# Perceiver layer on one core: the context statistics of a pair are finished half a pair later, and two semaphores become one

## The chip, the cores and the metric

The kernel is one program on one core of a Trainium2 chip. The metric is device time in microseconds (us) of one execution. The engines are named as the profile names them: PE is TensorE, PEld its weight loads, ACT ScalarE, DVE VectorE, POOL GpSimd, and SP SyncE, which here only issues DMAs.

## The reference

A perceiver layer: cross attention of 128 latent rows to 12544 context rows, then self attention over the latents, then a linear layer with values rounded to fp8. Nearly all the work is the cross attention, and the change touches that part only.

```python
x = x + _L0_xattn_ref(_layernorm(x, axis=-1), ctx_1024, ...)   # D = 256, 16 heads of 64
...
ctx = layernorm(context, ln_c_w, ln_c_b)      # (v - mu) * rsqrt(var + 1e-5) * w + b, per context row
q = (lat @ Wq);  kv = ctx @ Wkv;  k, v = jnp.split(kv, 2, axis=-1)
attn = jnp.clip(jnp.einsum('bhnd,bhsd->bhns', q, k) * D ** (-0.5), -11.0, 11.0)
out = jnp.einsum('bhns,bhsd->bhnd', softmax(attn), v)
return out @ Wo + bo
```

## The kernel before

The 12544 context rows are 98 tiles of 128 rows, taken as 49 pairs. The program goes over all pairs twice (`PASSES = 2`), once for each half of the 16 heads. A pass is pair 0, then a hardware loop over pairs 1 to 40 that is unrolled by four (`LOOPED = 40`, `UNROLL = 4`), then pairs 41 to 48 written out. Each engine has its own instruction list; `passes(engine, pair)` runs the engine's `pair(p, i, phase)`, and inside it `b` is 0 and then 1 for the two tiles of the pair. The order of an engine's instructions is the order in the source; engines meet only through semaphores. `gp = p * PAIRS + i` numbers the pairs over both passes, `g = 2 * gp + b` the tiles.

What happens to one tile in a pass:

1. PE computes `values` for the next tile (6 matmuls of 512 columns, `mm3`, L456 to L458) and its `scores` in two halves (12 matmuls), then `weighted_sum` of this tile (8 matmuls of 256 columns, L495). `weighted_sum` waits for `s_plo` and `s_vlo`. All operands are split into a high and a low part.
2. ACT makes the high part of the probabilities (`p_high`, L802), the high part of the next tile's values (`v_high`, L788) and its two exponentials (`exps`, L795). At the end of `b == 0` it also makes `d_hi` (L857), the high part of the context columns of pair `gp + 2`; it waits for `s_row` first. ACT's next instruction after it is `p_high` of tile `b == 1`.
3. DVE clips the exponentials (`clip`, L964), adds the denominators (`add_den`, L977), makes the low part of the probabilities (`p_low`, L968) and of the values (`v_low`, L953). At the start of `b == 0` it computes `difference` (L958) for pair `gp + 3`, and at the start of `b == 1` `d_low` (L948) for pair `gp + 2`, which waits for `d_hi`.

The context's LayerNorm is folded into the weights, which needs for each context row 1/sigma (`c_rstd`, the scale of L788, L795 and L953) and sigma itself. Sigma of a pair must stand as a row in partition 0 of `diff`, which is the operand of `d_hi` and `d_low`. Only pass 0 computes these statistics; pass 1 reads `rstd_all` and `sig_all` back. In pass 0, pair `gp` makes those of pair `gp + 3`, through this chain:

- DVE, in `b == 0`: two `bn_stats` (L937), two `bn_aggr` (L940), and `ctx_veps` (L944, signals `s_cvar`).
- POOL, `ctx_rstd` (L402 to L407): three powers, in the order `sig_all` (L405), `c_rstd` (L406), `rstd_all` (L407).
- SP, `pair` (L358 to L364): it waits for the sigma of pair `gp + 3`, then `sigma_row` (L311 to L314) issues two DMAs, each of which gathers 128 numbers of `sig_all` into half of the row. Behind them in SP's queue stand `load_rows` and `load_columns` of the next pair.
- ACT, in the next pair: `d_hi` (L857), once both DMAs have landed; then DVE's `d_low` (L948) in `b == 1` of that pair.

`c_veps` has two buffers, so `ctx_veps` must come after the powers of two pairs earlier. This is what the waits for `s_crstd` in front of it are for.

Pairs 41 to 44 of pass 0 carry extra work, the folding of the second half of the weights (`KEY_STEPS`, `QK_STEPS`, `VALUE_STEPS`).

Of the kernel before, what the change touches and what calls it, by code (L numbers as in the profile page):

```python
# [6 lines left out]
ALU = mybir.AluOpType  # L7
# [16 lines left out]
def perceiver_layer(  # L24
# [5 lines left out]
    PAIRS = ctx.shape[0]  # L30
# [24 lines left out]
    with ExitStack() as stack:  # L55
# [3 lines left out]
        def sem(name):  # L59
            return stack.enter_context(nc.semaphore(name))  # L60
# [48 lines left out]
        neg_half, half_pow = sb("neg_half", [P, 2]), sb("half_pow", [P, 2])  # L109
# [12 lines left out]
        c_veps = [sb(f"c_veps{s}", [P, 2]) for s in range(2)]  # L122
        rstd_all, sig_all = (sb(n, [P, TILES]) for n in ("rstd_all", "sig_all"))
# [59 lines left out]
        s_cst = sem("ctx_stats_ready")  # L183
        s_cag = sem("ctx_mean_var_ready")
        s_cvar = sem("ctx_variances_ready")
        s_sig = sem("ctx_sigma_stored")
        s_crstd = sem("ctx_rstd_stored")
        s_diff = sem("ctxT_differences_ready")
        s_row = [sem(f"sigma_row{s}_loaded") for s in range(2)]
        s_sigp = sem("first_sigma_row_computed")  # L190
# [86 lines left out]
        def step_of(p, i, b):  # L277

            return 2 * (i - LOOPED - 1) + b if isinstance(i, int) and i > LOOPED else -1
# [7 lines left out]
        def stored(p, i, ahead):  # L287

            if isinstance(i, int) and i + ahead >= PAIRS:
                p, i = p + 1, i - PAIRS  # L290
            return 2 * (i + ahead + 1) if p == 0 else 2 * PAIRS + i + ahead + 1

        def landed(p, i, phase, ahead, n):

# [4 lines left out]
        @block.sync  # L299
        def _(sp):  # L300
            def load_rows(gp_slot, i):
                pick = bass.ds(i, 1)
                sp.dma_start(x_pair[gp_slot][:, :, :], ctx[pick, :, :, :].rearrange("i s b d -> (i s) b d"))\
                  .then_inc(s_xin[gp_slot], 16)

            def load_columns(gp_slot, i):
                pick = bass.ds(i, 1)
                sp.dma_start(t_pair[gp_slot], ctxT[pick, :, :, :].rearrange("i s k q -> (i s) k q"))\
                  .then_inc(s_tin[gp_slot], 16)

            def sigma_row(gp_slot, i):  # L311
                for b in range(2):
                    sp.dma_start(diff[gp_slot][0:1, 0, b * P:(b + 1) * P], sig_all[:, bass.ds(2 * i + b, 1)],
                                 allow_slow_non_contiguous=True).then_inc(s_row[gp_slot], 16)  # L314

            sp.dma_start(x_sb[:, :], x_rows).then_inc(s_x, 16)
            sp.dma_start(x_pair[0][:, :, :], ctx[0, :, :, :]).then_inc(s_xin[0], 16)
            sp.dma_start(t_pair[0], ctxT[0, :, :, :]).then_inc(s_tin[0], 16)
            sp.dma_start(wq[:, 0, :, :], Wq[:, 0, :, :]).then_inc(s_wq[0], 16)
            load_rows(1, 1)  # L320
            load_columns(1, 1)
            sp.dma_start(wkv[:, 1, 0, :, :], Wv[:, 0, :, :]).then_inc(s_wv[0], 16)
            sp.dma_start(wq[:, 1, :, :], Wq[:, 1, :, :]).then_inc(s_wq[1], 16)
            for n in range(2, SLOTS):
                load_rows(n, n)
                load_columns(n, n)
            for n in range(1, 3):
                sp.wait_ge(s_sig, n + 1)
                sp.wait_ge(s_diff, n + 1)
                sigma_row(n % 2, n)  # L330
            sp.dma_start(wkv[:, 0, 1, :, :], Wk[:, 1, :, :]).then_inc(s_wk[1], 16)
            sp.dma_start(wkv[:, 1, 1, :, :], Wv[:, 1, :, :]).then_inc(s_wv[1], 16)

            def late(dst, src):
                sp.dma_start(dst, src, allow_slow_non_contiguous=True).then_inc(s_late, 16)

            scale_all = bass.AP(f_scale.tensor, 0, [[0, P], [1, 1]])
            bias_all = bass.AP(f_bias.tensor, 0, [[0, P], [1, D]])
            late_loads = [(bo_row[:, :], row(bo))]
            for n, (w, a, b_) in enumerate(((aWq, aAq, aBq), (aWk, aAk, aBk), (aWv, aAv, aBv), (aWo, aAo, aBo))):  # L340
                late_loads += [(aw[n][:, :, :], rows(w)), (aa[n], a), (abT[n][:, :], b_.rearrange("d r -> r d"))]
            late_loads += [(abv_row[:, :], row(abv)), (abo_row[:, :], row(abo)),
                           (f_bytes[:, :, :], rows(f_weight.bitcast(U8))), (f_ws[:, :], scale_all), (f_b[:, :], bias_all)]
            assert 16 * len(late_loads) == LATE

            def pair(p, i, phase):
                gp = p * PAIRS + i
                static = isinstance(i, int)
                ended = static and p == PASSES - 1
                if not (ended and i + 4 >= PAIRS):  # L350
                    over = static and i + 4 >= PAIRS
                    ni = i + 4 - PAIRS if over else i + 4
                    if p == 0 and not over:
                        sp.wait_ge(s_cst, 2 * gp + 2)
                        load_rows(slot(p, phase, 4, SLOTS), ni)
                    sp.wait_ge(s_diff, gp + 1)
                    load_columns(slot(p, phase, 4, SLOTS), ni)
                if not (ended and i + 3 >= PAIRS):  # L358
                    over = static and i + 3 >= PAIRS
                    ni = i + 3 - PAIRS if over else i + 3  # L360
                    if p == 0 and not over:
                        sp.wait_ge(s_sig, gp + 4)
                    sp.wait_ge(s_diff, gp + 4)
                    sigma_row(slot(p, phase, 3, 2), ni)  # L364
                if static and p == 0 and i > LOOPED:
                    at = (i - LOOPED - 1) * 3
                    for dst, src in late_loads[at:at + 3]:
                        late(dst, src)
                if static and p == 1 and i == 0:
                    sp.wait_ge(s_wkEp, 2 * PASSES)  # L370
                    sp.wait_ge(s_wvp, KD * PASSES)
                    for half in range(2):
                        sp.dma_start(wo2[half * DH:(half + 1) * DH, :, :], Wo).then_inc(s_wo, 16)

            assert (PAIRS - LOOPED - 1) * 3 >= len(late_loads)
            passes(sp, pair)


            sp.wait_ge(s_out, 16)
# [3 lines left out]
        def _(pool):  # L383
# [18 lines left out]
            def ctx_rstd(gp, s, s4, i):  # L402
                pool.wait_ge(s_cvar, gp + 1)
                pair_cols = bass.ds(2 * i, 2)
                pool.tensor_tensor(sig_all[:, pair_cols], c_veps[s][:, :], half_pow[:, :], ALU.pow).then_inc(s_sig, 1)  # L405
                pool.tensor_tensor(c_rstd[s4][:, :], c_veps[s][:, :], neg_half[:, :], ALU.pow).then_inc(s_crstd, 1)  # L406
                pool.tensor_tensor(rstd_all[:, pair_cols], c_veps[s][:, :], neg_half[:, :], ALU.pow).then_inc(s_crstd, 1)  # L407

# [44 lines left out]
        def _(pe):  # L453
# [91 lines left out]
            pe.wait_ge(s_latT, KD)  # L545
            for c in range(CH):
                q_heads(0, CHUNK_M[c], Q_BANK[c])
            pe.wait_ge(s_sig, 1)
            for b in range(2):
                ins = pe.matmul(LAT_BANK[0:1, b * P:(b + 1) * P], sig_all[:, b:b + 1], ident[:, :], start=True, stop=True)  # L550
            ins.then_inc(s_sigp, 1)
# [364 lines left out]
        def _(dve):  # L916
# [25 lines left out]
            def ctx_veps(gp, s):  # L942
                dve.wait_ge(s_cag, 2 * gp + 2)
                dve.tensor_scalar(c_veps[s][:, :], c_mv[s][:, :, 1], EPS, None, ALU.add).then_inc(s_cvar, 1)  # L944
# [17 lines left out]
            def clip(g, b):  # L962
                dve.wait_ge(s_exp, CH * g + CH)
                dve.tensor_scalar(ex[b][:, :, :], ex[b][:, :, :], EXP_LO, EXP_HI, ALU.max, ALU.min).then_inc(s_clip, 1)  # L964
# [77 lines left out]
            def pair(p, i, phase):  # L1042
                gp = p * PAIRS + i
# [3 lines left out]
                new_stats = p == 0 and not (static and i + 3 >= PAIRS)  # L1047
                s3, s3_4 = slot(p, phase, 3, 2), slot(p, phase, 3, SLOTS)
                for b in range(2):
                    g = 2 * gp + b  # L1050
                    more1 = not (ended and over and b == 1)
# [10 lines left out]
                    p_low(g, b)  # L1062
                    if b == 1 and more1:
                        dve.wait_ge(s_crstd, stored(p, i, 1))
                    if more1:
                        v_low(g + 1, s4, 1 - b)
                    if b == 0 and new_stats:
                        ctx_stats(gp + 3, landed(p, i, phase, 3, SLOTS), s3_4, 0)
                        ctx_stats(gp + 3, landed(p, i, phase, 3, SLOTS), s3_4, 1)
                    if b == 0 and new_stats:  # L1070
                        dve.wait_ge(s_cst, 2 * gp + 8)
                        dve.wait_ge(s_crstd, stored(p, i, 1))
                    if more1:
                        clip(g + 1, 1 - b)
                    if b == 0 and new_stats:
                        ctx_aggr(s3, 0)
                        ctx_aggr(s3, 1)
                        ctx_veps(gp + 3, s3)
                    extra = step_of(p, i, b)
                    if p == 0 and extra in QK_STEPS:  # L1080
                        n = extra - QK_STEPS[0]
# [153 lines left out]
```

## Time and profile before

| | |
|---|---|
| three runs | 1102.31, 1104.02, 1105.48 us; median 1104.02 |
| the profiled execution | 1105.48 us, of which the profile's span covers 1103.7 us |
| granted PE clock, mean | 0.981 of full speed |
| busy in the span | PE 1076.9, PEld 906.3, DVE 924.3, ACT 665.1, POOL 183.7 us |

All traces come from the one profiled execution. A time in a trace counts from the start of its span. A timeline has a line for each instruction, or for a few equal ones in a row (x2, x8), with start, duration, engine, source line and what is written and read; in brackets at the end stands how long the engine was idle before it and who ended that. Instructions of one engine overlap a little: the next one starts some 0.08 us before the recorded end of DVE's instruction, so the distance from start to start is what counts in a sum.

### The profile page before, as it was taken

The numbers are of one execution on the slowest core, as the hardware profiler recorded it, in microseconds if no ns is written. First come the engines' busy times: TensorE is split into PE (matmuls) and PEld (weight loads), VectorE is DVE, ScalarE is ACT, GpSimd is POOL, SyncE is SP. The second block draws the span as 40 slices with busy tenths as digits, with TensorE's granted clock in tenths as the row PEclk, the third lists the DMA queues.
The fourth block names the chain that finished last, engine by engine and source line by source line (L and its number), as shares of the span: only waits on it lengthen the run. The fifth ranks groups of instructions, "written<-read, shape, count | busy, mean of one in ns | idle before, by whom it ended". The sixth has DMA issues, their size and how long they took to land.

```text
span 1103.7 us, 18091 instructions
## 1 busy us (share of the span) xinstructions
PE 1076.9 (98%) x5452; PEld 906.3 (82%) x5452; DVE 924.3 (84%) x1307; ACT 665.1 (60%) x929; POOL 183.7 (17%) x214
## 2 busy tenths in 40 slices
PE   8999999999999999999999999999999999889887
PEld 6888888888888888878888888888888888778754
DVE  4999999999999999778888888888888888876763
ACT  4666666666666666556666666666666666545511
POOL 3323323332332233111000000000000000000000
PEclk9999999999999999999999999999999999989976
DMA  4322122212212221242421111111111111110000
GB/s 177 111 73 71 48 71 71 63 56 71 71 56 63 71 71 48 68 73 61 91 59 43 43 29 43 43 37 34 43 43 29 43 43 43 29 30 1 1 1 6
DMA packets 60527, 58.65 MB, mean 53 GB/s; under 512 B 39347, under 2 KB 40790, under 8 KB 60374
## 3 DMA queue, kind: packets, MB, share of 16 engines
q1 hardware_dynamic: 60070, 57.67, 18.6%
q10 hardware_dynamic: 432, 0.66, 0.2%
q8 instruction: 14, 0.23, 0.1%
q14 instruction: 11, 0.09, 0.0%
HBM read 58.07 MB, written 0.13 MB: 53 GB/s over the span
## 4 chain that ended last, share of the span: by engine, by line
PE 93%; DVE 4%; issue 3%; ACT 0%; POOL 0%; POOLq 0%; DVEq 0%; ACTq 0%
PE wide L456 24%; PE wide L457 24%; PE wide L458 24%; PE wide L495 17%; DVE rden L1103 1%; PE wide L642 1%; DVE ph L968 1%; PE wide L503 1%; PE wide L510 1%; PE wide L525 0%; DVE den_all L977 0%; PE wide L531 0%; PE wide L518 0%; PE wide L635 0%; DVE osum L1099 0%
## 5 line engine op out<-in xcount | busy, mean ns | idle before, releaser
L795 ACT ACTIVATE ex<-wide,c_rstd 128x512 f32<-128x512 f32 x392 | 270.6, 690 | 245.8 <-PE wide L458 245.8
L456 PE MATMUL wide<-qk_hi,d_hi 128*128 128x512 f32 x784 | 305.7, 390 | 0.0
L458 PE MATMUL wide<-qk_hi,d_lo 128*128 128x512 f32 x784 | 305.4, 390 | 0.0
L457 PE MATMUL wide<-qk_lo,d_hi 128*128 128x512 f32 x784 | 305.3, 389 | 0.0
L802 ACT CAST ph<-ex 128x1024 fp32r<-128x1024 f32 x196 | 206.7, 1054 | 107.3 <-DVE ex L964 107.3
L968 DVE TENSOR_TENSOR ph<-ex,ph 128x1024 fp32r<-128x1024 f32 x196 | 238.8, 1219 | 1.8 <-ACT ph L802 1.8
L964 DVE TENSOR_SCALAR ex<-ex 128x1024 f32<-128x1024 f32 x196 | 136.2, 695 | 124.2 <-ACT ex L795 124.1
L495 PEld LDWEIGHTS wide<-ph,vhl 128*128 128x128 f32 x1568 | 214.4, 192 | 29.2 <-DVE ph L968 13.7
L977 DVE TENSOR_TENSOR den_all<-den_all,ex 128x1024 f32<-128x1024 f32 x194 | 236.5, 1219 | 0.2
L495 PE MATMUL wide<-ph,vhl 128*128 128x256 f32 x1568 | 222.6, 285 | 9.3 <-DVE ph L968 9.1
L456 PEld LDWEIGHTS wide<-qk_hi,d_hi 128*128 128x128 f32 x784 | 147.4, 188 | 31.9 <-DVE qk_lo L982 0.3
L457 PEld LDWEIGHTS wide<-qk_lo,d_hi 128*128 128x128 f32 x784 | 147.4, 188 | 30.7
L458 PEld LDWEIGHTS wide<-qk_hi,d_lo 128*128 128x128 f32 x784 | 147.3, 188 | 30.7
L456 PE MATMUL wide<-wv_hi,d_hi 128*128 128x512 f32 x392 | 158.9, 405 | 1.7 <-DVE vhl L953 1.7
L457 PE MATMUL wide<-wv_lo,d_hi 128*128 128x512 f32 x392 | 155.2, 396 | 0.0
L458 PE MATMUL wide<-wv_hi,d_lo 128*128 128x512 f32 x392 | 153.1, 391 | 0.0
L953 DVE SCALAR_TENSOR_TENSOR vhl<-wide,c_rstd,vhl 128x512 fp32r<-128x512 f32 x196 | 146.1, 745 | 4.1 <-ACT vhl L788 4.1
L788 ACT ACTIVATE vhl<-wide,c_rstd 128x512 fp32r<-128x512 f32 x196 | 133.5, 681 | 12.2 <-PE wide L458 11.8
L411 POOL COPY c_rstd<-rstd_all 128x2 f32 (+1 forms) x49 | 26.5, 540 | 470.9 <-ACT ex L795 442.6
L405 POOL TENSOR_TENSOR sig_all<-c_veps,half_pow 128x2 f32 (+1 forms) x49 | 46.3, 946 | 348.7 <-DVE c_veps L944 348.7
L458 PEld LDWEIGHTS wide<-wv_hi,d_lo 128*128 128x128 f32 x392 | 74.0, 189 | 17.1
L456 PEld LDWEIGHTS wide<-wv_hi,d_hi 128*128 128x128 f32 x392 | 74.8, 191 | 13.3 <-issue 3.4
(158 smaller groups left out, 651.2 us busy)
## 6 DMA issues: line engine op xcount, KB each, us to landing
t_all<-in_ctxT_dram SPq DMA_DIRECT2D x98, 384.0 KB, 3.1
x_pair<-in_ctx_dram SPq DMA_DIRECT2D x49, 256.0 KB, 2.7
diff<-sig_all SPq DMA_DIRECT2D x194, 0.5 KB, 1.9
wkv<-in_Wo_dram SPq DMA_DIRECT2D x2, 1024.0 KB, 10.1
wq<-in_Wq_dram SPq DMA_DIRECT2D x2, 512.0 KB, 7.6
wkv<-in_Wv_dram SPq DMA_DIRECT2D x2, 512.0 KB, 6.3
wkv<-in_Wk_dram ACTq DMA_DIRECT2D x1, 512.0 KB, 4.7
wkv<-in_Wk_dram SPq DMA_DIRECT2D x1, 512.0 KB, 3.5
```

What stands on the lines that cost most here:

```text
L405: pool.tensor_tensor(sig_all[:, pair_cols], c_veps[s][:, :], half_pow[:, :], ALU.pow).then_inc(s_sig, 1)
L456: pe.matmul(dst, hi, mhi, start=start, stop=False)
L457: pe.matmul(dst, hi, mlo, start=False, stop=False)
L458: return pe.matmul(dst, lo, mhi, start=False, stop=stop)
L495: ins = pe.matmul(acc[m][:, a, :, :], vhl[b][:, 2 * m + a, :, :].rearrange("p n d -> p (n d)"), ph[b][:, at, :, :], start=start and a == 0 ...
L788: act.activation(vhl[b][:, :, 0, :], v_bank[:, :].rearrange("p (h d) -> p h d", h=HP), ACT.Identity, scale=c_rstd[s4][:, b:b + 1]).then_in ...
L795: act.activation(ex[b][:, c * HC:(c + 1) * HC, :], sc_bank[c][:, :].rearrange("p (h q) -> p h q", h=HC), ACT.Exp, scale=c_rstd[s4][:, b:b ...
L802: act.copy(ph[b][:, :, 0, :], ex[b][:, :, :]).then_inc(s_phi, 1)
L953: dve.scalar_tensor_tensor(vhl[b][:, :, 1, :], v_bank[:, :].rearrange("p (h d) -> p h d", h=HP), c_rstd[s4][:, b:b + 1], vhl[b][:, :, 0, : ...
L964: dve.tensor_scalar(ex[b][:, :, :], ex[b][:, :, :], EXP_LO, EXP_HI, ALU.max, ALU.min).then_inc(s_clip, 1)
L968: dve.tensor_tensor(ph[b][:, :, 1, :], ex[b][:, :, :], ph[b][:, :, 0, :].bitcast(F32), ALU.subtract)\
L977: dve.tensor_tensor(den[p], den[p], ex[b][:, :, :], ALU.add).then_inc(s_den, 1)
```

## The change

It makes two edits, both for pass 0 (in pass 1 only the value counted by one semaphore differs).

The order of DVE: `bn_aggr` and `ctx_veps` stood after the clip of `b == 0`, ahead of `d_low`. They now stand in `b == 1`, after `v_low` and ahead of that tile's clip. The two `bn_stats` stay in `b == 0`. The waits that belong to them move too.

The semaphores: `s_sig`, which the first of POOL's three powers signalled, is gone. All three now signal `s_crstd`, which counts three for each pair of pass 0, and SP waits until it has counted three for the pair whose sigma row it sends.

```diff
--- before.py
+++ after.py
@@ -183,8 +183,7 @@
         s_cst = sem("ctx_stats_ready")
         s_cag = sem("ctx_mean_var_ready")
         s_cvar = sem("ctx_variances_ready")
-        s_sig = sem("ctx_sigma_stored")
-        s_crstd = sem("ctx_rstd_stored")
+        s_crstd = sem("ctx_sigma_rstd_stored")
         s_diff = sem("ctxT_differences_ready")
         s_row = [sem(f"sigma_row{s}_loaded") for s in range(2)]
         s_sigp = sem("first_sigma_row_computed")
@@ -288,7 +287,7 @@
 
             if isinstance(i, int) and i + ahead >= PAIRS:
                 p, i = p + 1, i - PAIRS
-            return 2 * (i + ahead + 1) if p == 0 else 2 * PAIRS + i + ahead + 1
+            return 3 * (i + ahead + 1) if p == 0 else 3 * PAIRS + i + ahead + 1
 
         def landed(p, i, phase, ahead, n):
 
@@ -325,7 +324,7 @@
                 load_rows(n, n)
                 load_columns(n, n)
             for n in range(1, 3):
-                sp.wait_ge(s_sig, n + 1)
+                sp.wait_ge(s_crstd, stored(0, n, 0))
                 sp.wait_ge(s_diff, n + 1)
                 sigma_row(n % 2, n)
             sp.dma_start(wkv[:, 0, 1, :, :], Wk[:, 1, :, :]).then_inc(s_wk[1], 16)
@@ -359,7 +358,7 @@
                     over = static and i + 3 >= PAIRS
                     ni = i + 3 - PAIRS if over else i + 3
                     if p == 0 and not over:
-                        sp.wait_ge(s_sig, gp + 4)
+                        sp.wait_ge(s_crstd, stored(p, i, 3))
                     sp.wait_ge(s_diff, gp + 4)
                     sigma_row(slot(p, phase, 3, 2), ni)
                 if static and p == 0 and i > LOOPED:
@@ -402,7 +401,7 @@
             def ctx_rstd(gp, s, s4, i):
                 pool.wait_ge(s_cvar, gp + 1)
                 pair_cols = bass.ds(2 * i, 2)
-                pool.tensor_tensor(sig_all[:, pair_cols], c_veps[s][:, :], half_pow[:, :], ALU.pow).then_inc(s_sig, 1)
+                pool.tensor_tensor(sig_all[:, pair_cols], c_veps[s][:, :], half_pow[:, :], ALU.pow).then_inc(s_crstd, 1)
                 pool.tensor_tensor(c_rstd[s4][:, :], c_veps[s][:, :], neg_half[:, :], ALU.pow).then_inc(s_crstd, 1)
                 pool.tensor_tensor(rstd_all[:, pair_cols], c_veps[s][:, :], neg_half[:, :], ALU.pow).then_inc(s_crstd, 1)
 
@@ -545,7 +544,7 @@
             pe.wait_ge(s_latT, KD)
             for c in range(CH):
                 q_heads(0, CHUNK_M[c], Q_BANK[c])
-            pe.wait_ge(s_sig, 1)
+            pe.wait_ge(s_crstd, 1)
             for b in range(2):
                 ins = pe.matmul(LAT_BANK[0:1, b * P:(b + 1) * P], sig_all[:, b:b + 1], ident[:, :], start=True, stop=True)
             ins.then_inc(s_sigp, 1)
@@ -1062,20 +1061,19 @@
                     p_low(g, b)
                     if b == 1 and more1:
                         dve.wait_ge(s_crstd, stored(p, i, 1))
+                    if b == 1 and new_stats:
+                        dve.wait_ge(s_cst, 2 * gp + 8)
                     if more1:
                         v_low(g + 1, s4, 1 - b)
                     if b == 0 and new_stats:
                         ctx_stats(gp + 3, landed(p, i, phase, 3, SLOTS), s3_4, 0)
                         ctx_stats(gp + 3, landed(p, i, phase, 3, SLOTS), s3_4, 1)
-                    if b == 0 and new_stats:
-                        dve.wait_ge(s_cst, 2 * gp + 8)
-                        dve.wait_ge(s_crstd, stored(p, i, 1))
-                    if more1:
-                        clip(g + 1, 1 - b)
-                    if b == 0 and new_stats:
+                    if b == 1 and new_stats:
                         ctx_aggr(s3, 0)
                         ctx_aggr(s3, 1)
                         ctx_veps(gp + 3, s3)
+                    if more1:
+                        clip(g + 1, 1 - b)
                     extra = step_of(p, i, b)
                     if p == 0 and extra in QK_STEPS:
                         n = extra - QK_STEPS[0]
```

## Rows read from the trace of the kernel before

**Rows 1.** The page: busy us, share of the span and instructions of each engine.
```profile
PE 1076.9 (98%) x5452; PEld 906.3 (82%) x5452; DVE 924.3 (84%) x1307; ACT 665.1 (60%) x929; POOL 183.7 (17%) x214
```

**Rows 2.** Windows, one per pass: busy us (x instructions), clock, DMA share, GB/s.
```profile
160.00:240.00 80.00, 80.00 (x413) 68.37 (x412) 74.42 (x119) 51.69 (x72) 25.84 (x24) 1.00 0.21 62
560.00:640.00 80.00, 80.00 (x414) 68.56 (x413) 66.67 (x81) 51.39 (x72) 4.17 (x8) 1.00 0.14 40
```

**Rows 3.** Waits, 60 to 440 us, first and last of four: total, times, longest.
```profile
POOL sig_all L405 <- DVE c_veps L944: 262.1, 38, 7.0
...
DVE ex L964 <- ACT ex L795: 24.7, 75, 0.5
```

**Rows 4.** Waits of TensorE, 25 to 990 us: total us, times, longest.
```profile
PE wide L495 <- DVE ph L968: 6.2, 4, 2.9
```

**Rows 5.** Timeline of one pair of pass 0, VectorE: start us, duration us.
```profile
204.16 0.69 DVE L964 TENSOR_SCALAR ex<-ex 128x1024 f32<-128x1024 f32 x1 [0.23 <-ACT ex L795]
...
204.76 0.24 DVE L940 BATCH_NORM_AGGREGATE c_mv<-c_stats 128x2 f32<-128x6 f32 x2
...
205.04 0.17 DVE L944 TENSOR_SCALAR c_veps<-c_mv 128x2 f32<-128x2 f32 x1
...
205.12 0.68 DVE L948 TENSOR_TENSOR d_lo<-diff,d_hi 128x512 fp32r<-128x512 f32 x1
...
205.72 1.22 DVE L977 TENSOR_TENSOR den_all<-den_all,ex 128x1024 f32<-128x1024 f32 x1
...
206.85 1.22 DVE L968 TENSOR_TENSOR ph<-ex,ph 128x1024 fp32r<-128x1024 f32 x1
...
207.99 0.74 DVE L953 SCALAR_TENSOR_TENSOR vhl<-wide,c_rstd,vhl 128x512 fp32r<-128x512 f32 x1
...
209.17 0.70 DVE L964 TENSOR_SCALAR ex<-ex 128x1024 f32<-128x1024 f32 x1 [0.44 <-ACT ex L795]
```

**Rows 6.** The same timeline, GpSimd and the DMAs of the sigma row.
```profile
205.40 0.95 POOL L405 TENSOR_TENSOR sig_all<-c_veps,half_pow 128x2 f32 x1 [6.96 <-DVE c_veps L944]
...
206.31 1.17 POOL L406 TENSOR_TENSOR c_rstd<-c_veps,neg_half 128x2 f32<-128x2 f32 x1
...
206.49 1.15 SPq L313 DMA_DIRECT2D diff<-sig_all  x2
...
207.45 1.17 POOL L407 TENSOR_TENSOR rstd_all<-c_veps,neg_half 128x2 f32 x1
```

**Rows 7.** The same timeline, ScalarE and TensorE, and the next pair's `d_hi`.
```profile
204.88 1.05 ACT L802 CAST ph<-ex 128x1024 fp32r<-128x1024 f32 x1 [0.30 <-DVE ex L964]
...
208.12 1.04 PEld L495 LDWEIGHTS wide<-ph,vhl 128*128 128x128 f32 x8
...
208.25 1.12 PE L495 MATMUL wide<-ph,vhl 128*128 128x256 f32 x8
...
214.10 0.61 ACT L857 CAST d_hi<-diff 128x512 fp32r<-128x512 f32 x1
```

**Rows 8.** Line L313, 195 to 260 us: ns min/median/max of an issue; landing.
```profile
L313 SPq DMA_DIRECT2D diff<-sig_all x14: 491/500/507, 196.3 to 257.7; - x14
DMA to landing us min/median/max: 1.9/1.9/1.9
```

**Rows 9.** Timeline of GpSimd, first powers of pairs 43 and 44.
```profile
475.43 0.69 POOL L405 TENSOR_TENSOR sig_all<-c_veps,half_pow 128x2 f32<-128x2 f32 x1 [10.87 <-DVE c_veps L944]
...
488.58 0.69 POOL L405 TENSOR_TENSOR sig_all<-c_veps,half_pow 128x2 f32<-128x2 f32 x1 [10.87 <-DVE c_veps L944]
```

**Rows 10.** Timeline around GpSimd's copies, at two places.
```profile
506.20 0.18 POOL L411 COPY c_rstd<-rstd_all 128x2 f32<-128x2 f32 x1
...
562.86 0.70 DVE L964 TENSOR_SCALAR ex<-ex 128x1024 f32<-128x1024 f32 x1 [0.83 <-ACT ex L795]
563.07 0.52 POOL L411 COPY c_rstd<-rstd_all 128x2 f32 x1 [9.60 <-ACT ex L795]
563.47 0.69 DVE L948 TENSOR_TENSOR d_lo<-diff,d_hi 128x512 fp32r<-128x512 f32 x1
```

## The prediction

> **What bounds the kernel now.** I read the page first. PE is busy for 98% of the span [rows 1], but a busy PE need not be at its peak, so I compared a stretch of pass 0 with one of pass 1. They have the same number of matmuls in 80 us, 413 and 414, although DVE works 74.42 us in the first and 66.67 us in the second [rows 2]. The statistics of pass 0 thus cost DVE time but cost the kernel none: in both passes the pace is PE's. The waits agree. From 60 to 440 us no PE wait stands among the four kinds [rows 3], and over both passes the wait for DVE's `p_low` comes to 6.2 us in four places [rows 4]. The pace is 10.12 us a pair: the 14 sigma issues from 196.3 to 257.7 us are seven pairs of them, the last issue the second of its pair, 0.65 us behind the first, so (257.7 - 196.3 - 0.65) / 6 [rows 6, 8].
>
> Then I read one pair of the loop in the timeline, to see how close the others are behind PE. DVE's `p_low` of `b == 1` ends at 208.07, PE's weight load starts at 208.12 and the matmul it feeds at 208.25 [rows 5, 7]. That is the one place with hardly any room: what delays DVE there delays PE. The sigma chain has much room. Its first power ends at 206.35, the DMAs go out from 206.49 and 207.14, and the second lands 1.9 us later at 209.04 [rows 6, 8]; ACT uses the row at 214.10 [rows 7]. So the chain is 5.06 us early.
>
> **What the change takes off DVE's path.** Two `bn_aggr` and `ctx_veps` take 0.36 us, from 204.76 to 205.12 [rows 5], and leave the place ahead of `d_low`, `add_den` and `p_low`. In `b == 1` they fall into the 0.44 us in which DVE sat idle ahead of the clip [rows 5]. `p_low` then ends 0.36 us earlier, but PE was not waiting for it. Worth to the kernel: 0. The bound on the gain is the 6.2 us of [rows 4], all of it. I take 0, since in the loop there is no such wait.
>
> **What it does to sigma.** The row of pair `gp + 3` is now late for two reasons: `ctx_veps` comes after `v_low` of `b == 1`, and SP waits for the third power. And a loop closes that was open before: `d_low` of a pair is ahead of `ctx_veps` on DVE, `ctx_veps` releases the powers, these the DMAs, these the next pair's `d_hi`, and that the next pair's `d_low`. If one turn takes longer than 10.12 us, each pair loses the difference. Each step from its row:
>
> - `d_low` to `ctx_veps`, start to start: `d_low` 0.60, `add_den` 1.13, `p_low` 1.14, `v_low` 0.74 less 0.08 of overlap, the two `bn_aggr` 0.28 [rows 5]. Together 3.81 us.
> - `ctx_veps` to the first power, 205.04 to 205.40: 0.36 us [rows 5, 6].
> - The three powers: P, below.
> - End of a power to SP's issue: 206.35 to 206.49, 0.14 us. The second DMA goes out 0.65 us later (1.15 for both, 0.50 for one) [rows 6, 8]. Landing 1.9 us [rows 8]. Together 2.69 us.
> - `d_hi` 0.61 us [rows 7], and 0.03 until `d_low`, as `p_high` starts 0.03 us after the clip's end at 204.85 [rows 5, 7]: 0.64 us. From landing to `d_hi` I take nothing.
>
> That is 7.50 us + P, so P decides at 2.62 us. Before the change P is 3.22 us, from 205.40 to 207.45 + 1.17 [rows 6]. But one power can take 0.69 us, where DVE leaves it alone [rows 9]; three of these, overlapped by 0.04, make 2.0 us.
>
> **What P is.** In [rows 5, 6] each power ends 0.63 us after DVE starts its next instruction: 206.35 after 205.72, 207.48 after 206.85, 208.62 after 207.99. A power thus waits until the DVE instruction that is running lets go, and has 0.63 of its 0.69 us left: it starts to read about 0.06 us after its start. The clip blocks GpSimd as well: a copy takes 0.18 us beside other work, and 0.52 us when it starts inside a clip (562.86), ending 0.12 us after DVE's next instruction at 563.47 [rows 10].
>
> First turn: `d_low` can start at 204.76, `ctx_veps` at 208.57, the first power at 208.93, shortly before the clip at 209.17. The clip (0.61), `difference` (0.60, as `d_low`), `add_den` (1.13) start at 209.17, 209.78 and 210.38, `p_low` at 211.51. The third power gets in at the end of `add_den` and ends at 212.14: P = 3.21, a turn of 10.71. The second DMA lands at 214.83, 0.73 us after ACT wanted it. `d_low` starts at 215.47, `p_low` ends at 215.47 + 0.60 + 1.13 + 1.22 = 218.42, and the matmul, 0.18 us later, is at 218.60 in place of 218.37: PE loses 0.23 us.
>
> From the second turn on `ctx_veps` comes at 215.47 + 3.81 = 219.28. The exponentials are ready by 209.17 + 10.12 = 219.29, so the clip follows it at once, 0.08 us behind. Counted from the start of `ctx_veps`: clip 0.08 to 0.69, first power starts inside it at 0.36 and ends at 1.32. The second starts at 1.28 and reads at 1.34; `add_den` has started at 1.29, so it waits until 2.42 and ends at 3.05. The third waits for `p_low` until 3.56 and ends at 4.19. P = 3.83 us, a turn is 11.33 us, and each pair loses 1.21 us. This state holds itself up, for with later turns the clip stays right behind `ctx_veps`.
>
> The critical margin is 0.05 us, between 1.29 and 1.34. If the second power gets in there, it ends at 1.97 and the third at 3.05: P = 2.69, a turn of 10.19. If that luck holds in the first turn already (third power read at 210.43 against `add_den` at 210.38, done by 211.06), P is 2.13, and nothing is late. I take the blocked case, since the margin falls on that side by every row of the loop.
>
> **How many turns.** Rows made in pairs 0 to 40 are used in pairs 1 to 41, all at the loop's pace: one turn of 0.23 and 40 of 1.21 us, 48.6 us. The pairs after that carry folding work and last longer than a turn, 13.15 us from 475.43 to 488.58 [rows 9], so they hide the chain. In pass 1 nothing waits for powers. The loads behind the sigma DMAs in SP's queue go out some 5.7 us later but are wanted two pairs on: 0. The other waits on `s_crstd` speak of powers of two pairs ago or more: 0.
>
> **The sum.** The profiled execution took 1105.48 us around a span of 1103.7; with 48.6 us it would take 1154.1. It is the slowest of the three runs, 1.5 us above the median. From the median: 1104.0 + 48.6 = 1152.6, say 1153 us.
>
> The pages bear on the powers. The Trainium skill (SBUF — State Buffer, Who interferes with whom) states that a VectorE instruction with two SBUF inputs, or in a 2-port mode, and a GpSimd one that reads SBUF share a port pair, and that whoever is first holds it for its whole instruction, the other blocking fully. The first half agrees with [rows 5, 6, 10]; the second half would hold DVE back too, and here `p_low` starts at 206.85, 1.13 us after `add_den`, with a power running. By that rule the time would be that of the fourth rival.
>
> **The rivals.**
> - No change: the second or third power slips in, or the chain is a little shorter than my sum, and P stays under 2.62 us. For it speaks the margin of 0.05 us, against it the even 0.63 us of [rows 5, 6]. 1104 us; with a turn of 10.19, 1107 us.
> - A milder stall: the powers keep their 3.22 us, since a late chain falls on other DVE instructions than I think. 10.72 us a turn, 0.60 x 41 less the 0.36 us of new room: 24 us, 1128 us. For it: this is what 49 pairs show now.
> - Faster: DVE's 0.36 us of new room removes PE's stalls for `p_low` of [rows 4]. At most 6.2 us, 1098 us, and only if P is under 2.62 us. Against it: those stalls are four, none in the loop.
> - Powers hold DVE back: each power keeps the next DVE instruction waiting for its 0.63 us. By the same counting `difference` starts at 1.32, `add_den` at 2.55, the third power ends at 4.31: P = 3.95, 1.33 a turn, 53 us, 1157 us.
> - Slower than my sum: landing, or the wake-up after it, takes 0.3 us more in every turn, 12 us: 1165 us.
>
> **How the numbers follow.** Chances: my case 0.50, milder stall 0.12, no change 0.19 (of which 0.04 at 1107 us or a little above), faster 0.04, DVE held back 0.06, slower still 0.09. The range must leave out no more than 0.20: without 1104 us and the faster case it runs from 1107 to 1166 us. A difference within 0.3%, 3.3 us, is what a measurement of this kernel can't tell from none. Slower by more: 0.50 + 0.12 + 0.06 + 0.09 + 0.03 = 0.80. Within: 0.16. Faster: 0.04.
>
> **What the changed profile would show.** ACT's `d_hi` (L856 or so) waits for DMA in the loop, about 1.7 us a pair, where it never waited. The distance of two sigma issues is 11.3 us in pass 0 and 10.12 in pass 1. The second power takes 1.8 us instead of 1.17. PE waits for `p_low` some 1.2 us a pair in the loop, and a stretch of pass 0 has about 370 matmuls in 80 us, one of pass 1 still 414. Wrong at the root: the distance stays 10.12 us and `d_hi` is released by PE's scores. A distance of 10.7 us would mean the powers are right as they are and my phases wrong.

## The result and the profile after

The changed kernel took 1156.35 us in the median of four runs (1154.04 to 1159.28), the kernel before, run beside it, 1104.75 us. The ratio is 1.0464, with a 95% interval of 1.0421 to 1.0508: 4.6% slower, 51.6 us. The prediction was 1153 us.

The page of the changed kernel, its span and its busy times. They are to be set beside [rows 1]: every engine is busy for nearly as long as before (PE 9 us more, POOL 25 us more), but the span is 51.1 us longer.

```profile
span 1154.8 us, 18155 instructions
...
PE 1085.6 (94%) x5452; PEld 902.9 (78%) x5452; DVE 925.6 (80%) x1307; ACT 658.4 (57%) x929; POOL 208.5 (18%) x214
```

Two stretches of 80 us, one in each pass, with the columns of [rows 2]. The second is taken later, since pass 1 begins later. In pass 0 PE gets through 364 matmuls where it had 413; in pass 1 nothing changed. PE's clock is full in both, so the loss is waiting, not speed.

```profile
160.00:240.00 80.00, 72.70 (x364) 60.15 (x364) 65.88 (x105) 44.31 (x63) 27.11 (x21) 1.00 0.18 57
640.00:720.00 80.00, 80.00 (x413) 68.57 (x412) 66.82 (x79) 52.18 (x72) 4.18 (x8) 1.00 0.15 39
```

The chain of work that ended last, share of the span by engine. Before, PE held 93% of it. Now a chain through POOL, the sigma DMAs and ACT stands in it.

```profile
PE 54%; DVE 12%; issue 10%; POOL 10%; DMA 6%; ACT 3%; SPq 2%; POOLq 1%; DVEq 0%; ACTq 0%
```

The waits of the loop in pass 0 (60 to 480 us): total us, times, longest. Where [rows 3] had no PE wait and no wait for a sigma row, each pair now has one of each: `d_hi` waits 1.77 us for the row, and PE 1.11 us for `p_low`. (Line numbers of these instructions are one lower than before: `d_hi` is L856, `d_low` L947, the clip L963, `weighted_sum` L494.)

```profile
ACT d_hi L856 <- DMA diff<-sig_all: 65.4, 37, 1.8
DVE d_lo L947 <- ACT d_hi L856: 62.7, 37, 1.7
...
PE wide L494 <- DVE ph L967: 40.0, 36, 1.1
```

The timeline of one pair, with the first instructions of the next, answers to [rows 5] to [rows 7]:

```profile
202.95 0.69 DVE L947 TENSOR_TENSOR d_lo<-diff,d_hi 128x512 fp32r<-128x512 f32 x1 [1.67 <-ACT d_hi L856]
...
205.82 0.75 DVE L952 SCALAR_TENSOR_TENSOR vhl<-wide,c_rstd,vhl 128x512 fp32r<-128x512 f32 x1
...
206.76 0.17 DVE L943 TENSOR_SCALAR c_veps<-c_mv 128x2 f32<-128x2 f32 x1
206.87 0.69 DVE L963 TENSOR_SCALAR ex<-ex 128x1024 f32<-128x1024 f32 x1
...
207.11 1.00 POOL L404 TENSOR_TENSOR sig_all<-c_veps,half_pow 128x2 f32 x1 [7.60 <-DVE c_veps L943]
...
207.48 0.69 DVE L957 TENSOR_TENSOR diff<-t_all 128x512 f32<-128x512 f32 x1
...
208.08 1.77 POOL L405 TENSOR_TENSOR c_rstd<-c_veps,neg_half 128x2 f32<-128x2 f32 x1
208.08 1.22 DVE L976 TENSOR_TENSOR den_all<-den_all,ex 128x1024 f32<-128x1024 f32 x1
...
209.81 1.17 POOL L406 TENSOR_TENSOR rstd_all<-c_veps,neg_half 128x2 f32 x1
...
211.11 1.15 SPq L312 DMA_DIRECT2D diff<-sig_all  x2
...
213.75 0.62 ACT L856 CAST d_hi<-diff 128x512 fp32r<-128x512 f32 x1 [1.74 <-DMA diff<-sig_all]
...
214.41 0.69 DVE L947 TENSOR_TENSOR d_lo<-diff,d_hi 128x512 fp32r<-128x512 f32 x1 [1.66 <-ACT d_hi L856]
```

The loop that closed can be read from top to bottom. `d_low` at 202.95, `ctx_veps` at 206.76, the first power at 207.11. The first power starts inside the clip and ends at 208.11. The second starts at 208.08, at the moment `add_den` does, and takes 1.77 us. The third ends at 210.98, the DMAs go out at 211.11, the row releases `d_hi` at 213.75, and the next `d_low` starts at 214.41: 11.46 us after the one above. The starts of `d_low` over the whole trace, in the kernel before and in the changed one:

| `d_low` of pair | before, us | after, us | after later than before by, us |
|---|---|---|---|
| 1 | 43.05 | 42.69 | -0.36 |
| 2 | 53.15 | 53.59 | 0.44 |
| 3 | 63.28 | 65.08 | 1.80 |
| 41 | 448.24 | 501.80 | 53.56 |
| 42 | 463.33 | 515.63 | 52.30 |
| 51 (pass 1) | 563.47 | 615.99 | 52.52 |

So there is a first late turn of 10.90 us (pair 1 to 2), then 39 turns of 11.49 us in the mean, (501.80 - 53.59) / 39. PE's own loss ends sooner: its `weighted_sum` at 446.25, 453.06 and 459.87 us, in pairs 41 and 42 of the trace of before, comes at 498.55, 505.36 and 512.17, each 52.30 us later. The wait of pair 41's `d_low` no longer costs PE anything, since that pair carries folding work, and `d_low` falls back to PE's 52.30 us. The loss is still 52.5 us late in pass 1, at `d_low` 962.63 before, and 51.1 us from the next one on; that step is no part of the change (the last section says where it comes from).

### The profile page after: what moved, and what is told of

Same layout as the page of the kernel before. It is cut to its first block, busy times and chain, and to the rows that moved or that the text cites. A ratio compares the mean times of both kernels' runs of the same rounds, so it can differ in the third digit from the quotient of the medians.

```text
span 1154.8 us, 18155 instructions
## 1 busy us (share of the span) xinstructions
PE 1085.6 (94%) x5452; PEld 902.9 (78%) x5452; DVE 925.6 (80%) x1307; ACT 658.4 (57%) x929; POOL 208.5 (18%) x214
## 4 chain that ended last, share of the span: by engine, by line
PE 54%; DVE 12%; issue 10%; POOL 10%; DMA 6%; ACT 3%; SPq 2%; POOLq 1%; DVEq 0%; ACTq 0%
PE wide L455 14%; PE wide L456 13%; PE wide L457 13%; PE wide L494 10%; DMA diff<-sig_all 6%; POOL c_rstd L405 6%; DVE ph L967 5%; POOL rstd_all L406 4%; DVE vhl L952 2%; ACT d_hi L856 2%; SPq L312 2%; DVE den_all L976 2%; DVE rden L1101 1%; PE wide L641 1%; PE wide L502 1%
## 5 line engine op out<-in xcount | busy, mean ns | idle before, releaser
L794 ACT ACTIVATE ex<-wide,c_rstd 128x512 f32<-128x512 f32 x392 | 266.2, 689 | 200.2 <-PE wide L457 200.1
L494 PEld LDWEIGHTS wide<-ph,vhl 128*128 128x128 f32 x1568 | 211.4, 191 | 84.0 <-DVE ph L967 72.7
L494 PE MATMUL wide<-ph,vhl 128*128 128x256 f32 x1568 | 225.6, 287 | 51.7 <-DVE ph L967 51.4
L963 DVE TENSOR_SCALAR ex<-ex 128x1024 f32<-128x1024 f32 x196 | 136.2, 695 | 107.0 <-ACT ex L794 106.9
L787 ACT ACTIVATE vhl<-wide,c_rstd 128x512 fp32r<-128x512 f32 x196 | 133.7, 682 | 10.9 <-PE wide L457 10.6
L947 DVE TENSOR_TENSOR d_lo<-diff,d_hi 128x512 fp32r<-128x512 f32 x98 | 67.4, 688 | 68.9 <-ACT d_hi L856 67.2
L856 ACT CAST d_hi<-diff 128x512 fp32r<-128x512 f32 x96 | 59.2, 617 | 70.2 <-DMA diff<-sig_all 70.2
```

The source lines that it names most:

```text
L494: ins = pe.matmul(acc[m][:, a, :, :], vhl[b][:, 2 * m + a, :, :].rearrange("p n d -> p (n d)"), ph[b][:, at, :, :], start=start and a == 0 ...
L787: act.activation(vhl[b][:, :, 0, :], v_bank[:, :].rearrange("p (h d) -> p h d", h=HP), ACT.Identity, scale=c_rstd[s4][:, b:b + 1]).then_in ...
L794: act.activation(ex[b][:, c * HC:(c + 1) * HC, :], sc_bank[c][:, :].rearrange("p (h q) -> p h q", h=HC), ACT.Exp, scale=c_rstd[s4][:, b:b ...
L856: act.copy(d_hi[s2][:, :, :], diff[s2][:, :, :]).then_inc(s_dhi, 1)
```

## The experiments

The ratio is that to the kernel before, run beside each on the same chip; medians of different groups of runs are not to be compared to the microsecond. "Turn" is the distance of two `d_low` in the loop of pass 0. My theory is the loop through the sigma row: late `ctx_veps`, late powers, late DMAs, late `d_hi`, late `d_low`, late `ctx_veps`. The rivals are named with each run.

**Half of the change at a time.** e1 keeps the new order of DVE's work and lets SP go on after the first power (its wait for the first rows, ahead of the loop, changes in the same way, in e3 too).

```diff
-                        sp.wait_ge(s_crstd, stored(p, i, 3))
+                        sp.wait_ge(s_crstd, stored(p, i, 3) - 2)
```

> The changed kernel, but SyncE waits for the first of the three powers only (the order of VectorE's work stays changed). My theory, a loop through the sigma row: the two later powers, 2.87 us of the 3.87 us, leave the turn of 11.49 us, which becomes 8.6 us, under the 10.12 us of TensorE. Sigma issues 10.12 us apart, no wait of d_hi on the DMAs, about 1104 us, within 0.3% of the kernel before. Rival: the statistics standing ahead of the clip of b == 1 cost by themselves: still about 1156 us.

Measured: 1102.53 us, ratio 0.9986 (0.9964 to 1.0009). Turns of 10.12 us throughout, no wait of `d_hi` for the row.

e2 keeps the merged semaphore and puts DVE's order back, with its waits; the clip of `b == 0` stands ahead of these lines again.

```diff
-                    if b == 1 and new_stats:
+                    if b == 0 and new_stats:
                         ctx_aggr(s3, 0)
                         ctx_aggr(s3, 1)
                         ctx_veps(gp + 3, s3)
-                    if more1:
-                        clip(g + 1, 1 - b)
```

> The kernel before with the merged semaphore alone, the order of VectorE's work undone. My theory: the DMAs go out 2.3 us later, of 5.06 us of room, so 2.8 us are left and nothing is lost: within 0.3% of the kernel before, sigma issues 10.12 us apart. Rival: the wait for all three powers costs by itself: 5 to 50 us.

Measured: 1103.83 us, ratio 0.9994 (0.9973 to 1.0014), turns of 10.13 us. The row still comes in time: its DMAs go out at 208.67, and `d_hi`, which needs the row, runs at 214.00 without waiting for it.

```profile
208.67 1.16 SPq L312 DMA_DIRECT2D diff<-sig_all  x2
...
214.00 0.61 ACT L856 CAST d_hi<-diff 128x512 fp32r<-128x512 f32 x1
```

Neither half of the change costs anything that can be measured; the 52 us come only from both. A price of the new order or of the longer wait by itself is ruled out down to some 0.2%.

**How much of the wait it takes.** e3 has SP wait for two powers.

```diff
-                        sp.wait_ge(s_crstd, stored(p, i, 3))
+                        sp.wait_ge(s_crstd, stored(p, i, 3) - 1)
```

> The changed kernel with SyncE waiting for two of the three powers. My theory: the turn loses the third power, 1.14 us, and is 10.35 us; 39 turns of 0.23 us, less what is given back before and after the loop, 8 us: about 1112 us. Rival, that the stall is a state with a price of its own and not the sum of the chain: either 1104 or 1156 us.

Measured: 1103.47 us, ratio 0.9997 (0.9973 to 1.0022), turns of 10.12 us. My number was wrong: I had subtracted the third power from the late turn. The timeline of e3, of GpSimd, DVE and SP in one pair, shows why:

```profile
208.28 0.17 DVE L943 TENSOR_SCALAR c_veps<-c_mv 128x2 f32<-128x2 f32 x1
208.64 1.01 POOL L404 TENSOR_TENSOR sig_all<-c_veps,half_pow 128x2 f32 x1 [6.86 <-DVE c_veps L943]
...
208.92 0.70 DVE L963 TENSOR_SCALAR ex<-ex 128x1024 f32<-128x1024 f32 x1 [0.47 <-ACT ex L794]
...
209.30 0.87 POOL L405 TENSOR_TENSOR c_rstd<-c_veps,neg_half 128x2 f32<-128x2 f32 x1
...
209.53 0.69 DVE L957 TENSOR_TENSOR diff<-t_all 128x512 f32<-128x512 f32 x1
...
210.13 1.77 POOL L406 TENSOR_TENSOR rstd_all<-c_veps,neg_half 128x2 f32 x1
210.14 1.22 DVE L976 TENSOR_TENSOR den_all<-den_all,ex 128x1024 f32<-128x1024 f32 x1
210.31 1.15 SPq L312 DMA_DIRECT2D diff<-sig_all  x2
```

Here everything is in time, so the clip comes 0.64 us after `ctx_veps` and not 0.11 us. The first power starts ahead of the clip, the second inside it, and together they take 1.53 us (208.64 to 210.17) where the changed kernel takes 2.74 (207.11 to 209.85). With the other steps as in the changed kernel that makes a turn of about 9.1 us, which never gets late. The third power is the one that now meets `add_den`, and nobody waits for it.

**Do DVE's instructions set the powers' time?** e4 puts the aggregates and `ctx_veps` 0.65 us earlier, e5 0.61 us later. SP waits for all three powers in both.

In e4 they follow `p_low`, are gone from behind `v_low`, and the two waits that belong to them stand ahead of `p_low` (both not shown):

```diff
...
                     p_low(g, b)
+                    if b == 1 and new_stats:
+                        ctx_aggr(s3, 0)
+                        ctx_aggr(s3, 1)
+                        ctx_veps(gp + 3, s3)
                     if more1:
                         v_low(g + 1, s4, 1 - b)
```

In e5 they follow the clip, and are gone from ahead of it (not shown):

```diff
...
                     if more1:
                         clip(g + 1, 1 - b)
+                    if b == 1 and new_stats:
+                        ctx_aggr(s3, 0)
+                        ctx_aggr(s3, 1)
+                        ctx_veps(gp + 3, s3)
```

> The changed kernel with the aggregates and ctx_veps ahead of v_low in b == 1 in place of behind it, 0.65 us earlier; SyncE waits for all three powers. If VectorE's clip, difference, add_den and p_low block the powers: the first power now runs beside v_low, unblocked, the third ends with the release of add_den, the three take 3.36 us in place of 3.87, and the turn is 10.30 us: about 1110 us. If the powers' time does not hang on what VectorE runs beside them: 3.87 us and a turn of 10.82 us: about 1131 us.

Measured: 1104.2 us, ratio 0.9991 (0.9965 to 1.0017), turns of 10.12 us. The powers and `ctx_veps` in e4's timeline:

```profile
208.42 0.17 DVE L943 TENSOR_SCALAR c_veps<-c_mv 128x2 f32<-128x2 f32 x1
...
208.78 0.69 POOL L404 TENSOR_TENSOR sig_all<-c_veps,half_pow 128x2 f32 x1 [7.94 <-DVE c_veps L943]
...
209.43 1.02 POOL L405 TENSOR_TENSOR c_rstd<-c_veps,neg_half 128x2 f32<-128x2 f32 x1
...
210.08 0.88 POOL L406 TENSOR_TENSOR rstd_all<-c_veps,neg_half 128x2 f32 x1
```

The three take 2.18 us, from 208.78 to 210.96. Neither number that I gave was right, for the reason of e3: I had worked out the late case, and this kernel is in time. But the same three powers that take 3.87 us in the changed kernel take 2.18 us here, so their time is not a fixed one.

> The changed kernel with the aggregates and ctx_veps behind the clip of b == 1, 0.61 us later; SyncE waits for all three powers. If VectorE's instructions block the powers: they start beside difference in place of the clip, still end with the release of p_low, take 3.27 us, and the turn stays at 11.47 us: about 1156 us, as the changed kernel. If not: 3.87 us and a turn of 12.1 us: about 1180 us.

Measured: 1151.87 us, ratio 1.0448 (1.0394 to 1.0501). `ctx_veps` is 0.61 us later and the turn no longer, as forecast: 11.46 us. But every fourth turn is 10.76 us, once in each round of the unrolled loop. Two consecutive pairs of e5, first the one that makes the short turn:

```profile
173.50 0.17 DVE L943 TENSOR_SCALAR c_veps<-c_mv 128x2 f32<-128x2 f32 x1
...
173.85 0.69 POOL L404 TENSOR_TENSOR sig_all<-c_veps,half_pow 128x2 f32 x1 [8.23 <-DVE c_veps L943]
173.99 0.69 DVE L957 TENSOR_TENSOR diff<-t_all 128x512 f32<-128x512 f32 x1 [0.32 <-issue]
...
174.50 0.73 POOL L405 TENSOR_TENSOR c_rstd<-c_veps,neg_half 128x2 f32<-128x2 f32 x1
...
175.20 1.17 POOL L406 TENSOR_TENSOR rstd_all<-c_veps,neg_half 128x2 f32 x1
...
184.26 0.17 DVE L943 TENSOR_SCALAR c_veps<-c_mv 128x2 f32<-128x2 f32 x1
184.34 0.69 DVE L957 TENSOR_TENSOR diff<-t_all 128x512 f32<-128x512 f32 x1
...
184.62 0.96 POOL L404 TENSOR_TENSOR sig_all<-c_veps,half_pow 128x2 f32 x1 [8.25 <-DVE c_veps L943]
...
185.55 1.17 POOL L405 TENSOR_TENSOR c_rstd<-c_veps,neg_half 128x2 f32<-128x2 f32 x1
```

In one, DVE sits idle for 0.32 us, the first power starts 0.14 us before `difference` and takes 0.69 us. In the other `difference` has started 0.28 us earlier, the power takes 0.96 us, and the second 1.17 in place of 0.73. All three take 2.52 us in the first (173.85 to 176.37) and 3.23 in the second (184.62 to 187.85; forecast 3.27), and the 0.71 us between them are the difference of the two turns. This is the same program in the same execution: what DVE is running when a power starts decides how long it takes.

**Two alignments of one program.** If e3 is fast only because it is in time, one delay should make it slow for the rest of the loop. e6 adds powers that nobody reads, in pair 0 alone, ahead of its sigma. e7 does the same to e1, as a control. (The tile `kick` is allocated in another line, not shown.)

```diff
+                if static and p == 0 and i == 0:
+                    pool.wait_ge(s_cvar, 4)
+                    for n in range(4):
+                        pool.tensor_tensor(kick[:, 2 * n:2 * n + 2], half_pow[:, :], half_pow[:, :], ALU.pow)
```

> e3 (SyncE waits for two powers), with four extra powers on GpSimd ahead of the sigma of pair 0 alone, written to a tile that nobody reads. They make one sigma row late, once. Theory of two alignments: with the turn in time, the first power gets ahead of the clip and two powers take 1.53 us, a turn of 9.2 us; with it late, the clip comes ahead and they take 2.74 us, a turn of 10.36 us, which keeps it late. So the one delay tips the whole loop: turns of 10.36 us to pair 41, 1 to 2 us for the delay and 9 us for the turns, about 10 us over e3. Rival, one alignment only: the delay costs its 1 to 2 us once and the pairs go back to 10.12 us.

> e1 (SyncE waits for the first power), with the same four extra powers in pair 0. Here the late turn would be 8.6 us, under 10.12 us, so by both theories the delay costs 1 to 2 us once and the pairs after it are 10.12 us again: it is the control of e6.

Measured: e6 1112.6 us, ratio 1.0059 (1.0031 to 1.0087), but its ten execution times lay in two groups, four from 1105.0 to 1107.5 and six from 1112.6 to 1120.1. The profiled one was of the first group and went back to turns of 10.12 us. e7: 1104.21 us, ratio 0.9991 (0.9973 to 1.001), one group, turns of 10.12 us after pair 2. The delay itself was larger than my 1 to 2 us: from `d_low` of pair 0 to that of pair 2 the trace of e7 has 3.9 us more than that of e1, and e6 has 4.6 us more than e3. e6 alone was thus inconclusive. Its windows, with the columns of [rows 2] (the granted clock is the third number from the end), show what the kick of four did besides:

```profile
44.00:48.00 4.00, 2.84 (x13) 2.02 (x11) 1.43 (x2) 2.08 (x4) 0.00 (x0) 1.00 0.51 164
48.00:52.00 4.00, 2.41 (x12) 2.13 (x13) 3.97 (x9) 1.93 (x4) 1.25 (x2) 0.84 0.00 2
52.00:56.00 4.00, 4.00 (x15) 3.19 (x14) 3.47 (x5) 1.72 (x3) 2.61 (x2) 0.74 0.04 0
56.00:60.00 4.00, 4.00 (x23) 3.46 (x22) 2.75 (x4) 2.83 (x4) 0.00 (x0) 1.00 0.50 164
```

PE stood still for 2.75 us, its granted clock was 0.84 and then 0.74 in the mean of these stretches, and so PE came late itself. In pair 1 the two powers already took the 2.7 us of the late case (50.75 to 53.47), but its row, issued at 53.62, landed at about 56.2 us (0.64 to the second DMA and 1.9 to land), and ACT was ready for it only at 57.12: the chain had caught up. e9 therefore has two extra powers (`range(2)`), and e10 runs e6 once more.

> e6 with two extra powers in pair 0 in place of four. In e6's profiled execution the row was 3.4 us late, TensorE stood still for 2.75 us, its granted clock fell for a while, and TensorE came so late itself that the chain was in time again. Two powers make the row about 0.8 us late. Theory of two alignments: the late one holds from pair 1 to pair 41 with turns of 10.36 us, 8 to 9 us over e3, about 1112 us. Rival, one alignment: at most 1 us over e3.

> e6 again, one look: its ten executions lay in two groups, 1105 to 1107.5 us and 1112.6 to 1120 us, and its profile was of the first. Theory of two alignments: an execution of the second group shows turns of 10.36 us in the loop. Rival: it shows 10.12 us there and the time lies elsewhere. This look may fall in the first group again and then tells nothing.

Measured: e9 1114.12 us, ratio 1.0095 (1.0063 to 1.0128). Turns of 10.35 us from pair 2 on to pair 41, 39 in a row, where e3 has 10.12; the forecast was 10.36. From `d_low` of pair 0 to that of pair 41 its trace takes 9.9 us more than e3's, where I had 8 to 9. One of its pairs:

```profile
202.47 0.17 DVE L948 TENSOR_SCALAR c_veps<-c_mv 128x2 f32<-128x2 f32 x1
202.58 0.69 DVE L968 TENSOR_SCALAR ex<-ex 128x1024 f32<-128x1024 f32 x1
...
202.82 1.00 POOL L405 TENSOR_TENSOR sig_all<-c_veps,half_pow 128x2 f32 x1 [6.46 <-DVE c_veps L948]
...
203.79 1.77 POOL L406 TENSOR_TENSOR c_rstd<-c_veps,neg_half 128x2 f32<-128x2 f32 x1
...
205.69 1.15 SPq L313 DMA_DIRECT2D diff<-sig_all  x2
...
208.36 0.62 ACT L861 CAST d_hi<-diff 128x512 fp32r<-128x512 f32 x1 [0.63 <-DMA diff<-sig_all]
```

The clip is right behind `ctx_veps` again, the two powers take 2.74 us (202.82 to 205.56), and `d_hi` waits for the row. Except for two extra powers 160 us earlier, and the tile that they write, this is e3's program. e10 took 1105.24 us and was in time again. No trace shows an execution of e6's slower group, so that this group is the late alignment is likely but not shown.

e11 gives e4 the same small kick.

> e4 (the aggregates ahead of v_low, SyncE waits for all three powers) with two extra powers in pair 0. In time, its three powers took 2.18 us, a turn of 9.1 us. Late, by the rule that VectorE's clip, difference and add_den block them, 3.36 us and a turn of 10.30 us: 5 to 7 us over e4, about 1110 us, if the late alignment holds once entered. Rival: at most 1 us over e4.

Measured: 1111.5 us, ratio 1.0089 (1.0062 to 1.0117). Turns of 10.35 us; the forecast was 10.30. Its median is 7 us over that of e4, but the trace takes 9.9 us more than e4's from pair 0 to pair 41, and the two ratios lie 1.0% apart: the loss is nearer to 10 us than to my 5 to 7. The clip and the three powers of one pair:

```profile
202.05 1.14 POOL L405 TENSOR_TENSOR sig_all<-c_veps,half_pow 128x2 f32 x1 [6.95 <-DVE c_veps L948]
...
202.47 0.68 DVE L968 TENSOR_SCALAR ex<-ex 128x1024 f32<-128x1024 f32 x1
...
202.70 1.00 POOL L406 TENSOR_TENSOR c_rstd<-c_veps,neg_half 128x2 f32<-128x2 f32 x1
...
203.67 1.77 POOL L407 TENSOR_TENSOR rstd_all<-c_veps,neg_half 128x2 f32 x1
```

Together they take 3.39 us (202.05 to 205.44), and the 3.36 us that e4 had missed are met once the loop is late. One detail was not as forecast: the first power takes 1.14 us and not 0.69, since the clip begins before it is done. That costs the sum nothing, because the third power ends with the release of `add_den` either way.

**Does any of it gain?** e8 is e1 again, run more often.

> e1 once more, in more rounds, since its ratio to the kernel before left open whether it gains. My theory: p_low of b == 1 ends 0.36 us earlier but TensorE does not wait for it: 0 to 1 us, a ratio of 0.999 to 1.000. Rival: 2 to 4 us faster, as its profiled span of 1099.6 us would have it.

Measured: 1104.47 us, ratio 0.9996 (0.9978 to 1.0014). The 0.36 us ahead of `p_low` is worth nothing that can be measured; by the interval at most 2.4 us. No version was measurably faster than the kernel before.

## Why the prediction was right, and where it was off

**What the move takes off DVE: right.** `d_low` of pair 1 comes 0.36 us earlier, as worked out from [rows 5], and e1 and e8 show nothing measurable for it, as forecast: PE was not waiting there.

**The closed loop: shown.** Its signs are in the trace: `d_hi` waits for the DMA 1.77 us a pair (forecast 1.7), the second power takes 1.77 us (forecast 1.8), PE waits 1.11 us (forecast 1.2), 364 matmuls in 80 us (forecast about 370), pass 1 untouched. e2 opens the loop by putting `ctx_veps` ahead of `d_low` again; in e1 it stays closed, but a turn is shorter than PE's 10.12 us. In both the whole loss goes.

**The length of a turn: 0.16 us short.** 11.49 us against 11.33. By the pair in the timeline: `d_low` to `ctx_veps` 3.81 (forecast 3.81), to the first power 0.35 (0.36), powers 3.87 (3.83), issue and landing up to `d_hi` 2.77 (2.69), `d_hi` to `d_low` 0.66 (0.64). Half of the error is the landing: 0.13 to the issue, 0.64 to the second one, and then 2.00 us until `d_hi` starts, where I took the landing of 1.9 us and nothing for the wake-up. The first late turn was 10.90 us (forecast 10.71).

**The number of turns: two too many.** PE pays for pairs 2 to 40, one first turn and 38 full ones, not 40. The row made in pair 0 was in time: its second and third power took 0.98 and 0.78 us. And the row of pair 41 is late at no cost, since the folding work begins in that pair and not, as I counted, behind it.

These errors point in opposite directions: 0.44 us after pair 2 and 38 turns of 11.49 - 10.12 = 1.37 us are 52.5 us, where I had 0.23 and 40 of 1.21, 48.6 us. The short turn took some 6 us off the sum and the two turns too many put 2.4 back, so that 1153 came as near to 1156 us as it did is in part luck.

**The critical margin: it holds.** The forecast hung on 0.05 us between the second power's read and `add_den`. In the trace both start at 208.08, and the power takes 1.77 us there and in every pair from 2 to 40. e3 and e1 show the same tie one power further on (in e3 at 210.13 and 210.14), with the same outcome.

**The rivals.** The milder stall, the unchanged case and the gain are out by the time and the turn. That powers hold DVE back is not: its 1157 us and its turn of 11.45 us (7.50 and a P of 3.95) came nearer to the measured 1156.35 and 11.46 us than my own 1153 and 11.33. It is out by the timeline. In the changed kernel `difference` starts 0.61 us after the clip with a power waiting, and in e3 the clip starts at 208.92, 0.28 us after a power, and 0.03 us after the end of the exponential it needs (208.20 + 0.69), and `difference` follows 0.61 us later as ever. The rule of the Trainium skill that the prediction quoted (SBUF — State Buffer, Who interferes with whom), that whoever comes first holds the port pair and blocks the other fully, agrees here only in one direction: DVE blocks GpSimd. That is shown for powers of 128x2 elements alone.

**What my model lacked.** I followed the late state to its fixed point, and rightly for this change, since all three powers take 3.26 us also in time (e3: 208.64 to the third's end at 211.90). With the 7.6 us of the other steps that makes 10.9 us, over 10.12, and tips the loop by itself; the first late turn was 10.90. But I took the late state's durations for other kernels too. The forecasts for e3 and e4 missed by 8 and 6 us for it: these kernels have two alignments that hold once entered (10.12 and 10.35 us a pair, e9 and e11), and without a delay they stay in the fast one.

## What to carry to other kernels

Before you move a producer later, follow what it releases until the chain comes back to an instruction ahead of it on its own engine. If it does, the room is not the gap seen at the consumer, and the sum of the whole turn is to be set against the pair's time. Here a chain that was 5 us early came to lose 1.4 us in every pair by two edits, each free by itself. Near the limit the durations in the sum depend on whether the chain is late, so work out both alignments, and distrust a kernel that is in time by about a microsecond: in e3 the row lands at about 212.85 and `d_hi` runs at 213.85, and one late row at the start (e9) cost it 10 us.

## What the runs showed of the hardware

A power on GpSimd that starts 0.28 us before a clip does not delay the clip, but ends itself only 0.12 us after the clip's successor starts: 208.64 to 209.65 in e3, 1.01 us in place of 0.69. I read this as the clip blocking GpSimd's write as well as its read. `difference` does not do that: in e5 a power that starts 0.14 us before it still takes 0.69 us, and one that starts 0.28 us after it takes 0.96. Beside `v_low` a power takes 0.69 us too, as in e4.

A stop of PE for 2.75 us (e6) was followed by matmuls 0.43 us apart in place of 0.23 for about 3 us, with a granted clock of 0.84 and 0.74 in the mean of two stretches of 4 us, between its levels of 1.2 and 2.4 GHz; the matmuls 0.43 us apart are those at 1.2. The stops of 1.1 us in each pair of the changed kernel left it at 1.00.

A part of the difference between single executions comes from one place in pass 1, where PE twice waits 2.9 us for `p_low` (in the trace of before until 965.64 and 976.18). The 20 us from 960 us on have a granted clock of 0.80 there (span 1103.7), 0.91 in the trace of e1 (span 1099.6), and the corresponding stretch of the changed kernel, from 1012 us on, has 0.86. From the `d_low` at 962.63 us to the one two pairs on it is 28.13 us before, 26.68 in the changed kernel and 25.40 in e1. So the 1.4 us by which the spans of before and after come nearer to each other arise there, and 2.7 of the 4.1 us by which e1's span is shorter than that of before, which is why I don't read that span as a gain.
